# Epsilon inside the variance aggregate, one key scaled by VectorE, the output stores on swapped queues

**Trace summary.** One profiled execution on the slowest core, in us unless ns is written; L12 is line 12 of the kernel. 1 busy time (PEld: TensorE's weight loads), 2 busy tenths in 40 slices (PEclk: granted clock), 3 DMA queues, 4 the chain that ended last, 5 costly groups with the idle time before them and its releaser, 6 DMA issues.

```text
span 72.1 us, 1243 instructions
## 1 busy us (share of the span) xinstructions
PE 67.8 (94%) x355; PEld 52.8 (73%) x355; DVE 53.7 (74%) x172; ACT 51.6 (72%) x107; POOL 38.7 (54%) x47
## 2 busy tenths in 40 slices
PE   5999999999689999999999999999999999999960
PEld 2257457899259997876788878878877877879950
DVE  1388789699997559999994678999994396704580
ACT  3447598988585799999997699998788878430000
POOL 5433615792844299479998690009959115680000
PEclk9999999999999999999999999999999999999999
DMA  0874699999960000000006998000000000000013
GB/s 2 239 210 147 150 290 331 320 329 339 339 197 17 0 0 0 0 0 0 0 18 180 281 217 314 27 5 0 0 0 0 0 0 0 0 9 5 0 36 110
DMA packets 9267, 7.41 MB, mean 103 GB/s; under 512 B 728, under 2 KB 7340, under 8 KB 9260
## 3 DMA queue, kind: packets, MB, share of 16 engines
q1 hardware_dynamic: 8444, 6.93, 32.7%
q10 hardware_dynamic: 816, 0.39, 1.8%
HBM read 7.04 MB, written 0.28 MB: 102 GB/s over the span
## 4 chain that ended last, share of the span: by engine, by line
PE 68%; SPq 7%; DMA 7%; DVE 7%; ACT 4%; issue 2%; POOL 1%
PE bank L1092 18%; PE bank L1096 18%; PE bank L1093 18%; DMA w2s<-in_L_ffn_w_dram 7%; PE bank L1135 5%; PE bank L1079 2%; PE bank L1002 2%; PE bank L1085 2%; PE bank L1080 2%; SPq L292 1%; DVE x L717 1%; SPq L287 1%; SPq L295 1%; DVE stats L722 1%; ACT probs L479 1%
## 5 line engine op out<-in xcount | busy, mean ns | idle before, releaser
L841 DVE TENSOR_TENSOR hidl<-bank,hidh 128x512 fp32r<-128x512 f32 x28 | 18.9, 685 | 5.3 <-ACT hidh L527 5.1
L520 ACT ACTIVATE bank<-bank,const_cols 128x512 f32<-128x512 f32 x28 | 19.3, 700 | 3.3 <-PE bank L1096 2.8
L527 ACT CAST hidh<-bank 128x512 fp32r<-128x512 f32 x27 | 16.8, 636 | 0.0
L367 POOL TENSOR_TENSOR w1l<-w1s,w1h 128x512 fp32r<-128x512 f32 x8 | 10.5, 1310 | 5.3 <-DVE w1h L616 3.2
L428 POOL TENSOR_TENSOR pT<-pT 128x512 f32<-128x512 f32 x5 | 6.5, 1305 | 11.0 <-DVE pT L852 10.8
L1092 PE MATMUL bank<-hidh,w2h 128*128 128x512 f32 x28 | 11.2, 401 | 0.0
L1096 PE MATMUL bank<-hidl,w2h 128*128 128x512 f32 x28 | 11.2, 399 | 0.0
L1093 PE MATMUL bank<-hidh,w2l 128*128 128x512 f32 x28 | 11.2, 398 | 0.0
L1096 PE MATMUL bank<-n2l,w1h 128*128 128x512 f32 x27 | 10.7, 397 | 0.0
L1093 PE MATMUL bank<-n2h,w1l 128*128 128x512 f32 x27 | 10.7, 396 | 0.0
L1092 PE MATMUL bank<-n2h,w1h 128*128 128x512 f32 x27 | 10.7, 396 | 0.0
(11 more groups left out here) (136 smaller groups left out, 125.1 us busy)
## 6 DMA issues: line engine op xcount, KB each, us to landing
w1s<-in_L_ffn_w_dram SPq DMA_DIRECT2D x8, 256.0 KB, 5.5
w2s<-in_L_ffn_w_dram SPq DMA_DIRECT2D x8, 256.0 KB, 5.6
weight_all<-weight_rows SPq DMA_DIRECT2D x7, 256.0 KB, 5.3
kv<-in_ctx_dram ACTq DMA_DIRECT2D x1, 256.0 KB, 3.0
xs<-in_x_dram SPq DMA_DIRECT2D x2, 128.0 KB, 3.1
kv<-in_ctx_dram SPq DMA_DIRECT2D x1, 256.0 KB, 3.6
out_dram<-result SPq DMA_DIRECT2D x2, 64.0 KB, 1.5
out_dram<-result ACTq DMA_DIRECT2D x2, 64.0 KB, 1.6
```

Source lines behind the costliest of these rows:

```text
L367: nc.gpsimd.tensor_tensor(w1l[:, e], w1s[:, e], w1h[:, e].bitcast(F32), ALU.subtract).then_inc(w1l_ready, 1)
L520: nc.scalar.activation(activated(n), chunk_ps(n)[:], ACT.Silu, bias=const_cols[:, n:n + 1]).then_inc(hid_ready, 1)
L527: nc.scalar.copy(hidh[:, n % H_BUFS], activated(n)).then_inc(hidh_ready, 1)
L841: nc.vector.tensor_tensor(hidl[:, n % H_BUFS], activated(n), hidh[:, n % H_BUFS].bitcast(F32), ALU.subtract).then_inc(hidl_ready, 1)
```

**Starting point.**

| | before |
|---|---|
| time, median of 3 | 73.69 us (73.66 to 73.85) |
| the profiled execution, its own time | 73.86 us |
| its span in the profile | 72.1 us |
| busy share: PE, DVE, ACT, POOL | 94%, 74%, 72%, 54% |
| granted TensorE clock | 1.0 |
| context rows of batch 1 on chip, first ScalarE use | 5.80 us |
| first scores start on TensorE | 6.95 us |
| third tile's x1 starts on VectorE | 16.97 us |
| first hidden product starts on TensorE | 21.26 us |
| last hidden or projection pass starts | 65.39 us |
| last `result` starts on VectorE | 69.75 us, 0.35 us long |

**Reference program.**

```python
def _layernorm(x, axis=-1, eps=1e-05):
    m = jnp.mean(x, axis=axis, keepdims=True)
    v = jnp.var(x, axis=axis, keepdims=True)
    return (x - m) / jnp.sqrt(v + eps)
...
    def _L0_xattn_ref(q, k, v, scale_factor, dropout_p):
        b, s, d = q.shape
        step = s // 4
        scale = q[:, ::step].reshape(b, -1)
        qk = jnp.einsum('bsd,btd->bst', q, k)
        softmax_qk = jax.nn.softmax(qk * scale[:, None, :], axis=-1)
        return jnp.einsum('bst,btv->bsv', softmax_qk, v)
...
    def _L0_ffn_ref(x, ...):
        res = x
        n = layer_norm(x, g1, be1)
        x = res + n + (n @ mix_w + mix_b)
        res = x
        n = layer_norm(x, g2, be2)
        flat = n.reshape(-1, D)
        probs = jax.nn.softmax(flat @ router_w, axis=-1)
        topw, topi = jax.lax.top_k(probs, TOP_K)
        combine = jnp.sum(jax.nn.one_hot(topi, E) * topw[..., None], axis=1)
        h = jax.nn.silu(jnp.einsum('td,edf->tef', flat, w1) + b1)
        y = jnp.einsum('tef,efd->ted', h, w2) + b2
        return res + jnp.einsum('te,ted->td', combine, y).reshape(B, S, D)
    x = x + _L0_xattn_ref(_layernorm(x), ctx_1024, ctx_1024, ...)
    return x + _L0_ffn_ref(_layernorm(x), ...)
```

**Change tried.**

- The epsilons come in as extra groups of `bn_aggr`: a group of count 0, mean 0 and a sum of squares of 128 epsilon stands beside the statistics, so that the aggregate gives the variance with epsilon. The seven instructions that made variances of x0 (three), x2 (four) go; the four that made both variances of x1 become a second `bn_aggr` for each tile, and the weights of the mixing product take up a constant factor.
- The query is made with its sign turned, so the negated reciprocal deviations (two instructions) go.
- The key (0, 1) is scaled by VectorE and not by GpSimd, and queries 1 and 0 are made ahead of the statistics of tiles 2 and 3.
- One of seven first matmuls on constants goes.
- SyncE's queue stores tiles 1 and 3 of the output and ScalarE's queue tiles 0 and 2, the other way round than before.

```diff
+EPS_OF_DOUBLED = EPS * EPS / (1.0 + EPS)
...
-    WARM_START = 7
+    WARM_START = 6
...
+        stats = sb("stats", [P, 2 * T + 1, 9])
+        stats1 = sb("stats1", [P, T, 12])
         meanvar = sb("meanvar", [P, 2 * T + 1, 2])
-        var0 = sb("var0", [P, T + 1])
-        var1 = sb("var1", [P, T, 2])
-        var2 = sb("var2", [P, T])
-        var_scale = sb("var_scale", [P, 2])
-        var_shift = sb("var_shift", [P, 2])
+        moments1 = sb("moments1", [P, T, 2, 2])
...
-        kvs_made = [(kvs_by_dve, [(0, 3), (1, 2)]), (kvs_by_act, [(0, 0), (0, 2), (1, 1), (1, 0), (1, 3)]), (kvs_by_pool, [(0, 1)])]
+        kvs_made = [(kvs_by_dve, [(0, 3), (0, 1), (1, 2)]), (kvs_by_act, [(0, 0), (0, 2), (1, 1), (1, 0), (1, 3)])]
...
-            for i in range(0, T, 2):
+            for i in range(1, T, 2):
...
-            scale_key(0, 1)
             mix_and_one()
             x_rstd(0)
             x_rstd(1)
...
-                nc.scalar.copy(mixwc[:], prep_ps[:, 0:D]).then_inc(mixwc_ready, 1)
+
+                nc.scalar.activation(mixwc[:], prep_ps[:, 0:D], ACT.Copy, scale=(1.0 + EPS) ** -0.5).then_inc(mixwc_ready, 1)
...
-            for i in range(1, T, 2):
+            for i in range(0, T, 2):
...
-            step(nc.vector.memset(var_scale[:, 0:1], 1.0 + EPS))
-            step(nc.vector.memset(var_scale[:, 1:2], 1.0))
-            step(nc.vector.memset(var_shift[:, 0:1], EPS * EPS))
-            step(nc.vector.memset(var_shift[:, 1:2], EPS))
+            step(nc.vector.memset(stats[:, :, 6:8], 0.0))
+            step(nc.vector.memset(stats[:, :, 8:9], D * EPS))
+            step(nc.vector.memset(stats1[:, :, 6:12], 0.0))
+            settle()
+            step(nc.vector.memset(stats1[:, :, 8:9], D * EPS_OF_DOUBLED))
+            step(nc.vector.memset(stats1[:, :, 11:12], D * (EPS - EPS_OF_DOUBLED)))
 
             dve.wait_ge(xrows_in, 16)
-            step(nc.vector.bn_stats(stats[0:QR, T], xrows[:]))
+            step(nc.vector.bn_stats(stats[0:QR, T, 0:6], xrows[:]))
             settle()
-            step(nc.vector.bn_aggr(meanvar[0:QR, T], stats[0:QR, T]))
-            settle()
-            nc.vector.tensor_scalar(var0[:, rows], meanvar[:, rows, 1], EPS, None, ALU.add).then_inc(var_rows_ready, 1)
+            nc.vector.bn_aggr(meanvar[0:QR, T], stats[0:QR, T]).then_inc(var_rows_ready, 1)
             dve.wait_ge(rstd_rows_ready, 1)
             nc.vector.tensor_scalar(qrows[:], xrows[:], meanvar[0:QR, T, 0:1], rstd0[0:QR, rows], ALU.subtract,
                                     ALU.mult).then_inc(qrows_ready, 1)
@@ -651,21 +643,18 @@
 
             def x_stats(i):
                 dve.wait_ge(x_in[i // TB], 16)
-                named(("stats", i), nc.vector.bn_stats(stats[:, i], xs[:, i]))
+                named(("stats", i), nc.vector.bn_stats(stats[:, i, 0:6], xs[:, i]))
 
             def x_aggregate(b):
                 for i in range(b * TB, (b + 1) * TB):
                     wait_step(("stats", i))
-                    named(("mean", i), nc.vector.bn_aggr(meanvar[:, i], stats[:, i]))
-
-            def x_variances(b):
-                for i in range(b * TB, (b + 1) * TB):
-                    wait_step(("mean", i))
-                nc.vector.tensor_scalar(var0[:, pair(b)], meanvar[:, pair(b), 1], EPS, None, ALU.add).then_inc(var0_ready[b], 1)
+                    nc.vector.bn_aggr(meanvar[:, i], stats[:, i]).then_inc(var0_ready[b], 1)
 
             def make_query(i):
-                wait_step(("mean", i))
-                nc.vector.tensor_scalar(qn[:, i], xs[:, i], meanvar[:, i, 0:1], None, ALU.subtract).then_inc(qn_by_dve, 1)
+
+                dve.wait_ge(var0_ready[i // TB], i % TB + 1)
+                nc.vector.tensor_scalar(qn[:, i], xs[:, i], meanvar[:, i, 0:1], -1.0, ALU.subtract,
+                                        ALU.mult).then_inc(qn_by_dve, 1)
...
-                wait_step(("minus_rstd", i // TB))
-                nc.vector.tensor_scalar(probs[:, i], score_ps[i][:], minus_rstd0[:, i:i + 1], None, ALU.mult, ALU.min,
+                dve.wait_ge(rstd0_ready[i // TB], 1)
+                nc.vector.tensor_scalar(probs[:, i], score_ps[i][:], rstd0[:, i:i + 1], None, ALU.mult, ALU.min,
                                         accum_out=expbias[:, i:i + 1]).then_inc(expbias_by_dve, 1)
...
-            def negated_rstd(b):
-                dve.wait_ge(rstd0_ready[b], 1)
-                named(("minus_rstd", b), nc.vector.tensor_scalar(minus_rstd0[:, pair(b)], rstd0[:, pair(b)], -1.0, None,
-                                                                 ALU.mult))
 
...
-                named(("stats1", i), nc.vector.bn_stats(stats[:, i], x1[:, i]))
+                named(("stats1", i), nc.vector.bn_stats(stats1[:, i, 0:6], x1[:, i]))
 
             def aggregate1(i):
                 wait_step(("stats1", i))
-                named(("mean1", i), nc.vector.bn_aggr(meanvar[:, i], stats[:, i]))
-
-            def variance1(i):
-                wait_step(("mean1", i))
-                nc.vector.scalar_tensor_tensor(out=var1[:, i], in0=var_scale[:], scalar=meanvar[:, i, 1:2], in1=var_shift[:],
-                                               op0=ALU.mult, op1=ALU.add).then_inc(var1_by_dve, 1)
+                step(nc.vector.bn_aggr(moments1[:, i, 0], stats1[:, i, 0:9]))
+                nc.vector.bn_aggr(moments1[:, i, 1], stats1[:, i]).then_inc(var1_by_dve, 1)
 
...
-                named(("stats2", i), nc.vector.bn_stats(stats[:, second + i], x2[:, i]))
+                named(("stats2", i), nc.vector.bn_stats(stats[:, second + i, 0:6], x2[:, i]))
 
             def aggregate2(i):
                 wait_step(("stats2", i))
-                named(("mean2", i), nc.vector.bn_aggr(meanvar[:, second + i], stats[:, second + i]))
-
-            def variance2(i):
-                wait_step(("mean2", i))
-                nc.vector.tensor_scalar(var2[:, i:i + 1], meanvar[:, second + i, 1:2], EPS, None,
-                                        ALU.add).then_inc(var2_by_dve, 1)
+                nc.vector.bn_aggr(meanvar[:, second + i], stats[:, second + i]).then_inc(var2_by_dve, 1)
...
             x_stats(1)
             x_stats(0)
             scale_key(0, 3)
+            scale_key(0, 1)
             x_aggregate(0)
+            make_query(1)
+            make_query(0)
             x_stats(2)
             x_stats(3)
-            make_query(1)
-            make_query(0)
             x_aggregate(1)
-            x_variances(0)
             scale_key(1, 2)
             make_query(2)
             make_query(3)
             query_turned(0)
-            x_variances(1)
-            negated_rstd(0)
             scale_mix()
             query_turned(2)
             row_max(1)
             query_turned(3)
             row_max(0)
-            negated_rstd(1)
             spread_be1()
             row_max(2)
...
             x1_stats(1)
             aggregate1(1)
-            variance1(1)
             attended(0)
             x1_stats(0)
```

More of the change, by code:

```diff
@@ L110, in xattn_moe_kernel @@
         w2l = sb("w2l", [P, E - 1, FC, D], F32R)
-        stats = sb("stats", [P, 2 * T + 1, 6])
+        stats = sb("stats", [P, 2 * T + 1, 9])
+        stats1 = sb("stats1", [P, T, 12])
         meanvar = sb("meanvar", [P, 2 * T + 1, 2])
-        var0 = sb("var0", [P, T + 1])
-        var1 = sb("var1", [P, T, 2])
-        var2 = sb("var2", [P, T])
-        var_scale = sb("var_scale", [P, 2])
-        var_shift = sb("var_shift", [P, 2])
+        moments1 = sb("moments1", [P, T, 2, 2])
         minus_half = sb("minus_half", [P, T])
@@ L131, in xattn_moe_kernel @@
         kTs = sb("kTs", [P, B, SK])
-        minus_rstd0 = sb("minus_rstd0", [P, T])
         probs = sb("probs", [P, T, SK])
@@ L226, in xattn_moe_kernel @@
         kvs_by_act = sem("kvs_by_act")
-        kvs_by_pool = sem("kvs_by_pool")
-        kvs_made = [(kvs_by_dve, [(0, 3), (1, 2)]), (kvs_by_act, [(0, 0), (0, 2), (1, 1), (1, 0), (1, 3)]), (kvs_by_pool, [(0, 1)])]
+        kvs_made = [(kvs_by_dve, [(0, 3), (0, 1), (1, 2)]), (kvs_by_act, [(0, 0), (0, 2), (1, 1), (1, 0), (1, 3)])]
         qT_by_dve = sem("qT_by_dve")
@@ L338, in _ @@
             pool.wait_ge(var_rows_ready, 1)
-            nc.gpsimd.tensor_tensor(rstd0[:, rows], var0[:, rows], minus_half[:, 0:1], ALU.pow).then_inc(rstd_rows_ready, 1)
+            nc.gpsimd.tensor_tensor(rstd0[:, rows], meanvar[:, rows, 1], minus_half[:, 0:1], ALU.pow).then_inc(rstd_rows_ready, 1)
             def x_rstd(b):
-                pool.wait_ge(var0_ready[b], 1)
-                nc.gpsimd.tensor_tensor(rstd0[:, pair(b)], var0[:, pair(b)], minus_half[:, 0:TB],
+                pool.wait_ge(var0_ready[b], TB)
+                nc.gpsimd.tensor_tensor(rstd0[:, pair(b)], meanvar[:, pair(b), 1], minus_half[:, 0:TB],
                                         ALU.pow).then_inc(rstd0_ready[b], 1)
@@ L347, in rstd1_of @@
                 pool.wait_ge(*made(var1_made, i))
```

(13 more changed lines are left out.)

**Outcome.** Change in run time: +1.1%.

| | before | after |
|---|---|---|
| time, median of 6 | 73.71 us (73.65 to 73.91) | 74.72 us (74.36 to 75.96) |
| ratio | | 1.0108, 95% interval 1.0071 to 1.0145 |
| profiled execution, its own time | 73.86 us | 75.78 us |
| its span in the profile | 72.1 us | 73.5 us |
| its time outside the span | 1.8 us | 2.3 us |

The change makes the kernel slower by 1.1% (0.7% to 1.45%), against a forecast of 73.6 us. Two of the six executions after, the profiled one among them, ran with a mean granted clock of 0.977 and took 75.8 and 76.0 us; the ratio leaves them out. The four others took 74.36 to 74.93 us (median 74.44) with spans of 72.1 to 72.7 us. So the comparison has 0.73 us to explain, and most of it is not in the span: an execution of 74.36 us has a span of 72.1 us, as long as that of the profiled execution before.

The account below looks back on a forecast made before the run. TensorE was taken as almost gapless from the first hidden product (21.26 us) to the last pass (65.39 us), so only its start and the tail count: 73.69 + 0.0 - 0.1 = 73.6 us, range 73.25 to 73.95.

Parts of the forecast that it names:

- The warming matmul: Strongest rival: query 2's delay goes through whole and TensorE's faster pace comes later, +0.3 us, 73.95 us; slower by over 0.3%: 0.20.
- The query behind the added key: VectorE at the front: key +0.20, wait for statistics +0.1, one variance instruction gone -0.04, so query 2 comes 0.25 us later.
- the shorter scale chain: At the front: buys nothing, since ScalarE waits there for the context rows until 5.80 us.
- The step that the attention moves with its first scores: TensorE's dense in-order list: first scores go from 6.95 to about 7.2 us and the whole attention moves by 0.2 us.
- the third tile's x1: In the norms: it waits for TensorE's attention product, so it goes from 16.97 to about 17.17 us.
- The norms: Up to the second norm: results reach GpSimd 0.15 to 0.3 us earlier, of which its list lets perhaps 0.1 through.
- The start of the hidden products: First hidden product on TensorE, at 21.26 us before: +0.2 - 0.1 - 0.1 = about 0.
- The stores: In the tail: last store moves to the queue with issue and landing each about 0.1 us shorter, 0.1 us off.

**Why the prediction was wrong.**

The forecast was 73.6 us with a range of 73.25 to 73.95, and most likely no difference that counts; the kernel became 1.1% slower, 0.73 us in the four executions at full clock. **The main cause is the warming matmul that was taken away:** the kernel before, with six instead of seven and nothing else, had a median span longer by 1.2 us, and the changed kernel with its seventh matmul back had one shorter by 0.95 us than with six and the stores put back (the stores alone changed nothing). **The second cause is the key's move off GpSimd, by 0.46 us behind the end of the span.** Against them the norms, the turned sign and the order of the queries together brought 0.75 us; they were not split.

| step by step (medians of all executions, partly on different chips) | span | outside | sum |
|---|---|---|---|
| kernel before | 72.0 | 1.81 | 73.8 |
| norms, queries, sign, stores changed | 71.25 | 1.84 | 73.1 |
| and the key on VectorE | 71.3 | 2.30 | 73.6 |
| and one warming matmul less (stores as before) | 72.25 | 2.28 | 74.5 |

Point by point:

- **The warming matmul** had no term in the forecast's sum. It stood only as a rival, with +0.3 us for it and the delay of query 2 together, and this is the step that failed: alone it costs 0.95 to 1.2 us. The clock column read 1.00 from the start, but the seven matmuls of 512 columns in the trace before lay 0.43 us apart (1.2 GHz), and the transposes halved their distances only at about 5.6 us. The seventh ended at 3.91 us, 0.15 us ahead of the first transpose. Without it the gap was 0.39 us in the changed kernel with its old stores and 0.68 us in the kernel before with six, and full pace came at about 8.7 and 9.3 us. In the latter trace TensorE's list is the chain of waits from 4.16 us on, so transposes and scores at half pace lengthen the kernel. What a matmul less changes is how often this happens: with six, seven of ten and nine of ten spans were long, with seven, two of ten and three of 31. Two traces speak against the gap as the whole reason. Behind 0.38 us in the changed kernel and behind 1.01 us in the kernel before with the key alone moved, full pace was there at once; in both the granted clock then fell, at 6.8 and about 7.4 us. Whether the gap or the missing work delays the rise stays open. The Trainium skill's page "TensorE: Matmul & The Clock Gate", in Part 1, says that "the default state is throttled, and activity releases the throttle" and that the moment varies from run to run. The traces agree: the rise came at 5.6 us in the kernel before and at 6.4 us in it with only its stores swapped, and by 3.9, at 4.8, 5.0 and 5.8 us in changed kernels with seven matmuls.
- **The query behind the added key** was forecast 0.25 us later, and the first scores and the whole attention with it. VectorE's list did get 0.22 us longer there, but the shorter scale chain, which the forecast let bring nothing, started it 0.12 us earlier, and query 2 was turned 0.11 us later. That the first scores came at 7.21 us where 7.2 was forecast is luck: in the profiled execution of the changed kernel transposes at half pace added the rest, and with the seventh matmul back TensorE waited for the transfer of the constants, which landed at 6.58 us. In two more traces with seven matmuls and the key on VectorE the scores came at 7.08 and 7.09 us, against 7.04 us with the key on GpSimd, and the first hidden product at 20.73 us in both, against 20.79. So the key costs nothing that these traces show inside the span, and with the key alone moved the median span stayed at 72.1 us. The step that the attention moves with its first scores failed as well. In the kernel before ScalarE waited 0.33 us, until 11.68 us, for a weight block that it casts in the middle of the attention, and the chain of waits ran through that block's transfer and not through TensorE. With the stores alone swapped the first scores were 0.28 us later, the block had landed by 11.46 us, and the third tile's x1 started 0.04 us earlier. In the changed kernel with seven matmuls ScalarE reached the block at 11.34 us without a wait, and that x1, forecast to go from 16.97 to 17.17 us, started at 16.80 us.
- **The norms** were right in mechanism and too small in size. The forecast let 0.1 us through to the second norm's first query; from the third x1 to that query on ScalarE it was 2.18 us before (16.97 to 19.15) and 1.94 us in the changed kernel with seven matmuls (16.80 to 18.74), 0.24 us less. The start of the hidden products was forecast unchanged; with seven matmuls it moved from 21.26 to 20.85 us. It did not end there: the first 512-wide hidden product came at 25.92 instead of 26.53 us, another 0.2 us gained, about as much as the low part of the first batch came sooner behind that start (its product 1.19 instead of 1.36 us after it). A further 0.25 us came between there and the last expert (64.61 against 65.46). It is in no single wait: the lead over the kernel before was 0.60 us at 37.8 us and 0.85 us at 64.1 us and grew evenly between. That stretch, from the first 512-wide product to the last expert, took 38.93 or 38.94 us in all four traces without the new norms and 38.68 or 38.69 us in all six with them; the reason stays open, and no step of the forecast had it.
- **The stores** were forecast to bring 0.1 us; alone they brought 0.00 us (ratio 0.9998). Medians of two transfers, 1.5 and 1.6 us, were read as 0.1 us in landing and 0.1 us in issue. Over ten traces landing reads 1.5 or 1.6 us on SyncE's queue and 1.6 us on ScalarE's, and in the trace before one issue takes 0.34 us on SyncE's and 0.34 to 0.36 us on ScalarE's; the end of the kernel did not move with it.
- **Outside the span** nothing was forecast, though the profiled execution before had both a time (73.86) and a span (72.1). The key's move takes one instruction from GpSimd, and 0.46 us came on top; a useless GpSimd instruction took it away again, while a spare semaphore changed nothing. The last piece of the instruction stream on queue 14 comes at 64 to 67 us with that instruction and 1 us behind the span without it, in ten traces of ten. That the late piece is itself what the end waits for, and that it is GpSimd's, is argued from this agreement and from the spare instruction; no record shows an engine waiting there. The Trainium skill's page "Runtime: NRT & Kernel Launch", under "Instruction fetch mechanics", says that each engine's instructions are refilled in blocks of 16 KiB while it works, at a cost that is "mostly hidden". The traces show blocks of about 16 KB on queue 8 but of about 8 KB on queue 14, so the size differs there from the page's, and where the last one falls behind the end the time outside the span is 0.46 us longer.
- **The fall of the granted clock** in the profiled execution after is not a mark of this change as far as the runs tell: it came in 2 of 6 executions of it, in none of 10 with the stores put back, in 1 of 10 with seven matmuls, in 1 of 10 of the kernel before with six, in 1 of 11 of it with the key alone moved, and in 2 of 31 of the kernel before. The two traces that hold it are the two in which full pace came inside the gap ahead of the first transpose; what brings it was not tested.

**What to carry to other kernels.**

A matmul that computes nothing may be a bridge: before one goes, see from the distances of like matmuls (not from the clock column) whether TensorE is already at full pace there, and what gap is left ahead of the next work. Look which wait ends last before a delay is passed on: here a weight block and the constants hid the later query. Compare the time less the span of every version, too: a step of it says that something behind the last record moved, and no engine's timeline shows it. Take several executions, since what a change moves may be how many of them are long. And when a change of several parts comes out wrong, split it, for here a gain of about 0.75 us lay under losses of 1.4 us.

**What the runs showed of the hardware.**

- The granted clock reads 1.00 from the first microsecond on, while 512-column matmuls lie 0.43 us apart until about 4 us. The 128-column transposes reach full pace (0.28 us busy instead of 0.42) between 3.9 and 9.3 us, by kernel and execution; two traces of programs that start alike had it at 5.6 and 6.4 us.
- Taking away one warming matmul of 0.43 us lengthened the median span by 0.95 and 1.2 us, in two pairs of kernels. The gap left in its place (0.38 to 0.68 us) does not decide alone: behind 0.38 and 1.01 us full pace was there at once in two traces.
- One GpSimd instruction less made the time outside the span 2.25 to 2.3 us instead of 1.8 us, in three pairs of kernels; a semaphore more or less made nothing (2.25 us).
- `bn_aggr` over three or four groups (9 or 12 numbers a partition) held VectorE's list for 0.11 and 0.09 us (16.14, 16.25 and 16.34 us after), as over two (0.12 us, 17.24 to 17.36 before); so an added constant in the variance costs no time there.
- A store of 64 KB landed after 1.5 or 1.6 us from SyncE's queue and 1.6 us from ScalarE's; which of the two carried the last one changed the time by a factor of 0.9998 (0.9977 to 1.0019).
